# A vision transformer layer on one core: first normalisation behind the routing, its transposes ahead of the embedding, their eviction ahead of the exponential

## What was changed

On VectorE the normalisation of block t moves from ahead of the routing's last two parts and the expert weights' split to behind them. On TensorE the six transposes of block t-1 move from behind the embedding of block t to ahead of it. On ScalarE their eviction moves from behind the exponential, the high half of the routed block and the second share to ahead of them. No instruction is added or removed.

```diff
@@ ScalarE, body(t)
                 if v < 0:
+                    if runs(t, 1):
+                        features()
                     if runs(t, 4):
                         exponentials()
                     if runs(t, 6):
                         high_routed()
                     if due:
                         second_share()
-                    if runs(t, 1):
-                        features()
                     if runs(t, 5):
                         attended()
@@ VectorE, body(t)
                     statistics(h1[f % H_RING], st1, mv1, "1", f + 1)
-                if runs(t, 0):
-                    normalise(h1[f % H_RING], mv1, rs1, xn1, "1", f + 1)
                 if t == 0:
...
                     ins.then_inc(s["split_lo"], 1)
+                if runs(t, 0):
+                    normalise(h1[f % H_RING], mv1, rs1, xn1, "1", f + 1)
                 if due_0:
                     route_steps(grp_0, 0)
@@ TensorE, body(t)
+                if runs(t, 1):
+
+                    pe.wait_ge(s["lo1"], g + 1)
+                    need(pe, s["v_set"], g)
+                    turn(xs1, token_bank[:].bitcast(F16), lambda n, c: (3 * n + c) * ROWS).then_inc(s["turned1"], 1)
                 if runs(t, 0):
...
                     embed(1).then_inc(s["embedded"], 1)
                 grp, counted = groups(t, 8)
                 early(0)
-                if runs(t, 1):
-
-                    pe.wait_ge(s["lo1"], g + 1)
-                    need(pe, s["v_set"], g)
-                    turn(xs1, token_bank[:].bitcast(F16), lambda n, c: (3 * n + c) * ROWS).then_inc(s["turned1"], 1)
                 if runs(t, 5):
```

## What the kernel has to compute

```python
h = tokens(x, W, b, class_token) + pos_embed          # 768 -> 192 per patch
n = layernorm(h)
q, k, v = split(n @ w_qkv)                            # 12 heads of 16
p = softmax(q . k[window of 13] * scale)
h = h + (p . v[window]) @ w_proj + b_proj
n = layernorm(h)
top_w, top_i = top_k(softmax(n @ router_w.T), 2)      # normalised to sum 1
out = h + sum_e w_e * (gelu(n @ w1[e] + b1[e]) @ w2[e] + b2[e])
```

## Baseline

| | |
|---|---|
| median of three runs | 1540.63 us (1539.32 to 1543.39) |
| profiled execution, its own time | 1542.81 us |
| its span | 1540.9 us |
| TensorE busy | 1422.7 us, 92% |
| VectorE busy | 1105.3 us, 72% |
| ScalarE busy | 664.2 us, 43% |
| GpSimd busy | 900.0 us, 58% |
| mean granted TensorE clock | 0.981 |
| chain of waits, by engine | PE 56%, DVE 16%, POOL 11%, issue 8%, ACT 3% |

### Its profile

How to read it: one execution, slowest core, us unless ns; L and a number is a source line. 1 busy time by engine, 2 the same in 40 slices (tenths; PEclk the granted TensorE clock), 3 DMA queues, 4 the chain that set the end, 5 groups by cost and what they waited for, 6 DMA issues and landing times.

```text
span 1540.9 us, 51189 instructions
## 1 busy us (share of the span) xinstructions
PE 1422.7 (92%) x17688; PEld 1181.5 (77%) x17689; DVE 1105.3 (72%) x2824; ACT 664.2 (43%) x1148; POOL 900.0 (58%) x899
## 2 busy tenths in 40 slices
PE   4899999999999999999788899999999999999995
PEld 4788888888888888888566667777777777777774
DVE  2578888888888888788676686666666666666663
ACT  2455455454554555454445343333333333333331
POOL 4236566566665666565445776656666665665565
PEclk9999999999999999999899999999999999999998
DMA  5565565756675675755445475555555555555552
GB/s 168 173 191 151 160 194 152 208 155 188 164 197 142 171 202 145 201 159 137 103 87 95 74 155 75 76 73 74 77 73 73 74 74 73 75 74 73 73 73 31
DMA packets 305662, 189.18 MB, mean 123 GB/s; under 512 B 201977, under 2 KB 291397, under 8 KB 304477
## 3 DMA queue, kind: packets, MB, share of 16 engines
q1 hardware_dynamic: 241706, 118.06, 31.2%
q0 software_dynamic: 41680, 41.84, 18.4%
q10 hardware_dynamic: 22115, 27.08, 5.6%
HBM read 89.79 MB, written 65.29 MB: 101 GB/s over the span
## 4 chain that ended last, share of the span: by engine, by line
PE 56%; DVE 16%; POOL 11%; issue 8%; ACT 3%; ACTq 2%; DMA 2%; SPq 1%; another core or an unknown queue 1%; DVEq 0%; POOLq 0%
PE scores L1094 7%; PE qk L1109 7%; PE qk L1110 7%; PE qk L1111 7%; POOL sorted_scratch L501 5%; PE near L1094 5%; PE far L1094 3%; PE mixed L1094 3%; PE token_bank L1094 3%; PE qk L1205 3%; DVE qk L995 3%; PE near L1142 3%; POOL payload L513 2%; POOL os L538 2%; PE far L1218 2%
## 5 line engine op out<-in xcount | busy, mean ns | idle before, releaser
L501 POOL DMA_INDIRECT sorted_scratch<-payload,place x212 | 224.3, 1058 | 56.7 <-issue 56.3
L1142 PE MATMUL near<-we,both_patches 128*120 128x192 f32 x1272 | 224.1, 334 | 19.8 <-DMA both_patches<-in_xt 12.1
L1142 PEld LDWEIGHTS near<-we,both_patches 128*120 128x120 f32 x1272 | 208.2, 186 | 30.1 <-issue 28.2
L486 POOL DMA_INDIRECT out<-both_patches,token x111 | 203.7, 1835 | 37.4 <-issue 37.4
L486 POOL DMA_INDIRECT out<-v_side,token x108 | 200.2, 1854 | 37.7 <-issue 37.1
L576 ACT ACTIVATE stage<-near,bias 128x384 f32<-128x384 f32 x103 | 59.9, 581 | 360.4 <-PE near L1094 334.0
L1109 PE MATMUL qk<-w_hi,stage 128*128 x666 | 164.2, 247 | 2.8 <-DVE v_side L914 2.8
L1109 PE MATMUL qk<-w_hi,both_patches 128*128 x648 | 160.0, 247 | 5.2 <-issue 4.4
L1111 PE MATMUL qk<-w_hi,we 128*128 x666 | 164.2, 246 | 0.0
L1110 PE MATMUL qk<-w_lo,stage 128*128 x666 | 164.2, 246 | 0.0
L1111 PE MATMUL qk<-w_hi,both_patches 128*128 x648 | 159.9, 247 | 0.0
(11 more groups left out here) (259 smaller groups left out, 3689.3 us busy)
## 6 DMA issues: line engine op xcount, KB each, us to landing
both_patches<-in_xt SPq DMA_DIRECT2D x53, 720.0 KB
v_diag<-v_scratch SPq DMA_DIRECT2D x159, 89.2 KB
v_scratch<-v_side SPq DMA_DIRECT2D x53, 191.2 KB, 3.3
tabs<-tab_scratch SPq DMA_DIRECT2D x53, 180.0 KB
out<-h ACTq DMA_DIRECT2D x52, 180.0 KB
stage<-in_w ACTq DMA_DIRECT2D x8, 1152.0 KB
k_diag<-qk SPq DMA_DIRECT2D x436, 15.8 KB
stage<-in_w ACTq DMA_DIRECT2D x8, 576.0 KB
```

Of the source, the lines that this page charges most:

```text
L486: pool.indirect_dma_start(out=out, out_offset=bass.IndirectOffsetOnAxis(ap=token[k][:, n:n + 1], axis=0), in_=y[k % 2][:, n, :], in_offset ...
L501: pool.indirect_dma_start(out=sorted_dram, out_offset=bass.IndirectOffsetOnAxis(ap=at, axis=0), in_=payload[0:rows, 2 * (block % RING) + n ...
L1142: ins = pe.matmul(near[0:ROWS, n * D:n * D + D], patches[f % 2][:, x, n * ROWS:n * ROWS + ROWS], we[:, x, :], start=(x == 0), stop=(x == K ...
```

## A guess before measuring

TensorE, busy 93.46 of 100 us, was taken as the bound. Per pair of blocks -0.8 - 0.3 + 0.75 = about -0.35 us, times 26 -9 us, plus 2 us at the start: 1540.6 to 1534 us; predicted 1535, range 1518 to 1556.

## On the chip

The kernel now needs 1.2% more time.

The changed kernel takes 1560.8 us (median of seven runs, 1553.72 to 1566.82) against 1542.03 us of the kernel before in the same sessions (seven runs). The ratio is 1.012, with a 95% interval of 1.0097 to 1.0143: slower by 1.2%, and outside the range of the prediction, which ended at 1556 us.

What follows compares the result with a forecast made beforehand.

Steps and rivals of the forecast that it cites:

- What bounds the kernel here: TensorE is busy 93.46 of 100 us, so at most 6.5% of roughly 700 us is open, much of it small issue gaps.
- VectorE no longer waits for the reciprocal root, and this gains: VectorE ahead of routing: a 1.11 us wait goes in every second block, so the steps behind come 1.1 us earlier.
- The order of transposes and embedding is neutral on TensorE: TensorE: 0.48 us of transposes swap with 4.16 us of embedding; neutral, as the normalised block is ready well ahead.
- all that the start would lose: Start: first normalisation behind the weight splits and the turn ahead of the second embedding, +2 us once.
- The copy delays the exponential by 0.75 us: ScalarE: the copy stands between key DMA issues and exponential, so probabilities' transposes come up to 0.75 us later each block.
- the 1.1 us of VectorE cover the delay in every second block: Every second block: they also remove waits of 0.48 and 0.32 us; the other block gets 0.7 us of new wait.
- The strongest way to the other side: VectorE's 1.1 us vanish in other waits; exponential's delay paid fully every second block, +20 us, 1560 us; slower 0.29.

## Afterwards

### Why the prediction was wrong

The change moves three things, and it was forecast to gain 0.35%. It made the kernel 1.2% slower, 1560.8 us where 1535 us was forecast. The main cause is the third move: on ScalarE, the copy of the transposed block out of PSUM stands ahead of the exponential and of the high half of the routed block. With that copy alone put back the kernel took 1527.6 us, 0.8% faster than before the change; so the copy's place costs 2.0% of the time, about 31 us.

- **What bounds the kernel here: partly right.** Small waits of TensorE were named as all that is open. They were also what grew: in the stretch from 100 to 640 us, TensorE's waits ahead of the probabilities' transposes, which need the exponential, and for the routed block's low half went from 21.1 to 34.2 us, and were 12.3 us with the copy put back.
- **VectorE no longer waits for the reciprocal root, and this gains: right, a little oversized.** The sum put 1.1 us per pair of blocks on this side (0.8 us of waits for transposes and routed block, 0.3 us of smaller ones). The normalisation's move alone gave 1517.87 us, ratio 0.9864, which is 21 us or 0.8 us per pair. VectorE's waits for the root fell from 52.8 to 16.8 us. The reading behind it was too narrow: the wait was taken from one block of the pair (1.11 us), but it stands in nearly every block, 37 times in that stretch and 1.4 us on average.
- **The order of transposes and embedding is neutral on TensorE: right in the steady stretch, wrong at the start.** 45 blocks took 629.7 us without and 628.0 us with the transposes ahead of the embedding. But while the pipeline fills, the transposes wait 2.58 and 2.57 us for GpSimd's low half, and the embedding, which used to run during that time, stands behind them. The prediction allowed 2 us for all that the start would lose. The changed kernel's fourth exponential started 4.6 us later than before, and 5.3 us lie between the two kernels that differ in the transposes alone. The whole price of the early transposes was 0.6%, 8 to 10 us, and the rest of it was not traced to a cause.
- **The copy delays the exponential by 0.75 us: the mechanism was seen, and this is the step that failed by its size.** The prediction said that the 1.1 us of VectorE cover the delay in every second block and that 0.75 us per pair is left to pay. Its sum was already wrong there: the 1.1 us were spent twice, once to cover 0.75 us of delay and once to remove 0.8 us of waits. And VectorE's gain and ScalarE's delay don't add up on one path as it assumed. ScalarE runs without a pause from the attention's high half over four DMA issues (2.46 us) to the exponential. When VectorE hands over earlier, that path only starts earlier, and the copy's 0.76 us lengthen it in every block. Timed, the copy costs about 31 us / 53 blocks = 0.6 us per block, 1.2 us per pair where the sum had 0.75 us. With the early copy but the normalisation put back the kernel took 1570.62 us; beside the early copy, then, the normalisation's move was worth 0.8% instead of the 1.4% that it gave alone. The copy took part of VectorE's gain with it, instead of being covered by it.
- **What the prediction left out: the high half of the routed block is delayed too.** With the copy between the exponential and the high half, the exponential was back in its place, and the kernel still took 1550.89 us. That is 1.3 of the 2.0 points. TensorE then waited 20.0 us for the low half that GpSimd derives from it; with the copy behind both it waited 2.7 us. TensorE needs both results soon, and neither needs the copy.
- **The strongest way to the other side was named, with nearly the right time.** It said that VectorE's gain vanishes and that the exponential's delay is paid in full in every second block, and gave 1560 us; any loss of over 0.3% had a chance of 0.29. Of its reasons only a part holds: some 0.6 of the gain's 1.4 points vanished, and the copy was paid in every block, by way of the high half too. That its time is almost the measured one is luck.

With the measured terms the sum is -0.8 + 1.2 = +0.4 us per pair, 10 us over 26 pairs, and with 8 to 10 us for the transposes some 19 us; the medians differ by 18.8 us. This agreement confirms nothing by itself: the terms are the differences between kernels that lead one part at a time from the first to the changed one, so they have to add up to the whole.

That ScalarE's full path is the mechanism was shown by relieving it. Two of its four key DMA issues, 1.2 us, were given to SyncE, and nothing else was changed: the kernel with the early copy then took 1531.15 us, and the one with the late copy 1525.94 us. The copy's price fell from 2.0% to 0.1% by the ratios, to 0.3% by these medians, both within the noise. The same relief gained nothing clear of noise where the copy stood late.

Part of the loss is a second-order effect of the waits. In the changed kernel one block's four issues took 3.84 us, behind the two loads of an expert's weights; TensorE waited 2.47 us for the exponential, and its granted clock was 1.2 instead of 2.4 GHz for most of the 11.5 us that followed. Between the exponentials of the fourth and the 49th block the profiled execution was at the lower level for 34 us, against 10 us before and 7 us with the copy put back. The profiled executions show how the loss divides there. Between the changed kernel and the one with the copy put back, that stretch differs by 46.4 us (674.4 and 628.0 us): TensorE was idle for 30.8 us more (54.1 and 23.4 us) and busy for 15.6 us more (620.2 and 604.6 us) with the same work, which fits the lower clock (27 us more at half the clock cost some 14 us). The changed kernel's profiled execution was the slowest of its seven, so of the 31 us between the medians this gives no more than the rough proportion, two thirds waits and one third clock.

### What to carry to other kernels

A DMA issued from a compute engine takes that engine's time (four key DMAs, 2.46 us of ScalarE here), and an idle span marked "issue" on it may be full: before work is put "into the gap" ahead of a critical instruction, look at the engine's queue rows as well as at its busy rows. Put first, on each engine, the result that a waiting consumer needs next, since an input made ready early is worth little while its consumer stands behind others (1.7 us of waits here, against 31 us of price). A gain on one engine makes up for a delay on another only in full path sums, block by block and at the start too.

### What the runs showed of the hardware

VectorE and GpSimd slow each other down, and mostly the one that starts second pays. With the normalisation moved, VectorE's split of the expert weights falls on GpSimd's addition to the variance, which took 0.20 us elsewhere and 0.85 us here:

```profile
401.35 0.96 DVE L984 SCALAR_TENSOR_TENSOR w_lo<-stage,w_hi 128x768 f16<-128x768 f32 x1
401.51 0.85 POOL L491 TENSOR_TENSOR mv<-mv,eps 120x2 f32<-120x2 f32 x1
```

This is from the run with the normalisation moved alone; the GpSimd operation starts second and ends with the VectorE one. The Trainium skill, "GPSIMD Engine Reference", section "1. Specifications", says that GpSimd shares its SBUF interfaces with VectorE and contends with VectorE instructions that have two SBUF inputs; by that rule, the trace agrees, as the split reads two SBUF tiles. In the run with the copy between exponential and high half, the routed block's low half started beside such a split six times between 100 and 640 us and took 1.09 to 1.77 us instead of 0.88 us; once like this:

```profile
421.01 0.93 DVE L984 SCALAR_TENSOR_TENSOR w_lo<-stage,w_hi 128x768 f16<-128x768 f32 x1
421.06 1.63 POOL L513 TENSOR_TENSOR payload<-xn,payload 120x384 f16<-120x384 f32 x1 [1.12 <-ACT payload L613]
```

Where the low half starts first, it keeps its time and the split is the longer one, 1.65 us instead of 0.93 us, as in the run with the copy put back behind the high half:

```profile
211.57 0.89 POOL L513 TENSOR_TENSOR payload<-xn,payload 120x384 f16<-120x384 f32 x1 [1.10 <-ACT payload L613]
211.63 1.65 DVE L984 SCALAR_TENSOR_TENSOR w_lo<-stage,w_hi 128x768 f16<-128x768 f32 x1
```

So a delay of under a microsecond can also make the delayed operation longer. In the changed kernel seven low halves between 100 and 740 us took 1.12 to 1.72 us beside a split, and none took over 0.95 us with the copy put back. What share of the copy's price this is was not measured by itself.

TensorE's granted clock can fall behind a single short pause. In the changed kernel TensorE waited 2.47 us for the exponential, which stood behind four long issues and the copy:

```profile
379.62 3.84 ACTq L602 DMA_DIRECT2D k_diag<-qk  x4
...
385.31 1.20 PE L1172 MATMUL scores<-identf,prob 128*126 128x128 f32 x8 [2.47 <-ACT prob L606]
```

From the end of the pause on: the window, its length, busy times, and the granted clock as the third number from the end.

```profile
385.30:396.80 11.50, 11.49 (x135) 10.57 (x139) 5.30 (x22) 4.57 (x10) 4.71 (x6) 0.55 0.51 145
```

TensorE was busy for the whole window, at little more than half its clock; the product for queries and keys took 3.21 us there and 1.70 us in other blocks. The length of the pause alone does not decide it: in the run with the normalisation put back a pause of 2.17 us was followed by 11.3 us at a granted clock of 1.00.
